# Edge attention: one query product per chunk, issued ahead of the maxima's transposes, and node offsets made on ScalarE

### What is the reference?

```python
src, dst = (edge_index[0], edge_index[1])
ep = ef @ We + be
scores = jnp.einsum('ehd,ehd->eh', q[dst], k[src] + ep[:, None, :]) * scale
scores = scores * ew[:, None]
m = jax.ops.segment_max(scores, dst, num_segments=n)
m = jnp.where(jnp.isfinite(m), m, 0.0)
ex = jnp.exp(scores - m[dst])
s = jax.ops.segment_sum(ex, dst, num_segments=n)
attn = ex / s[dst]
out = jax.ops.segment_sum(attn[:, :, None] * v[src], dst, num_segments=n)
```

### What was edited?

TensorE makes all eight query products of a chunk into four PSUM banks before it signals once, instead of signalling after each half of two banks, and it waits for the whole chunk before to have been read. VectorE multiplies the 128x2048 keys by these queries in one instruction instead of two. In a slot of TensorE `queries(k, 0)` stands in front of `across(k - 1)`. The copy of a pair's window starts (nfc) and the difference negrel, two VectorE instructions, become three ScalarE instructions, placed behind `across_cuts` and in front of `hot_nodes`. `weigh` now waits for the packed edge data itself, and holds the engine at its wait.

```diff
@@ SyncE, window_in
-                    wait(sp, q_ps, 4 * (k - 1) + 2 * u + 2)
+                    wait(sp, q_ps, 2 * (k - 1) + u + 1)
@@ ScalarE
+                def relative(k, r, i):
+                    act.wait_ge(epk_ld[r], 32 * (i + 1))
+                    act.nop(nofuse=True)
+                    nc.scalar.copy(nfc[:, r, :], windows_all[:, bass.ds(4 * k, 4)]).then_inc(nfc_rdy, 1)
+                    act.wait_ge(nfc_rdy, k + 1)
+                    act.nop(nofuse=True)
+                    for u in range(2):
+                        ins = nc.scalar.activation(negrel[:, r, u, :], epk[:, r, u, :, 1], ACT.Identity, bias=nfc[:, r, u:u + 1], scale=-1.0)
+                    ins.then_inc(rel_rdy, 1)
@@ hot_nodes
-                    wait(act, q_ps, 2 * (c - 2) + 2)
+                    wait(act, q_ps, c - 1)
@@ ScalarE, start and slot
+                relative(0, 0, 0)
...
                     if runs(k + 1):
+                        relative(k + 1, after, i + (r + 1) // RING)
                         hot_nodes(k + 1, 0, after)
@@ TensorE, queries
-                    for n in range(2):
-                        wait(pe, q_used, 2 * c + n - 1)
-                        for j in range(CH // 2):
-                            last = nc.tensor.matmul(bank(Q_BANK + 2 * n, 2)[:, j * D:(j + 1) * D], hot_n[u][:, n * (CH // 2) + j, :], q_win[:, u, :], start=True, stop=True)
-                        last.then_inc(q_ps, 1)
+                    wait(pe, q_used, c)
+                    for j in range(CH):
+                        last = nc.tensor.matmul(bank(Q_BANK, 4)[:, j * D:(j + 1) * D], hot_n[u][:, j, :], q_win[:, u, :], start=True, stop=True)
+                    last.then_inc(q_ps, 1)
@@ TensorE, slot
+                    if runs(k):
+                        queries(k, 0)
                     if runs(k - 1):
                         across(k - 1)
                     if runs(k):
-                        queries(k, 0)
                         across_cuts(k)
@@ VectorE, multiply, scores, weigh
-                    for n in range(2):
-                        keys = kv[2 * r + u][:, n * (CH // 2):(n + 1) * (CH // 2), D:2 * D]
-                        dve.wait_ge(q_ps, 2 * c + n + 1)
-                        nc.vector.tensor_tensor(keys, keys, bank(Q_BANK + 2 * n, 2).rearrange("p (j n) -> p j n", j=CH // 2), ALU.mult).then_inc(q_used, 1)
+                    keys = kv[2 * r + u][:, :, D:2 * D]
+                    dve.wait_ge(q_ps, c + 1)
+                    nc.vector.tensor_tensor(keys, keys, bank(Q_BANK, 4).rearrange("p (j n) -> p j n", j=CH), ALU.mult).then_inc(q_used, 1)
...
-                    dve.wait_ge(q_used, 4 * k + 2 * u + 2)
+                    dve.wait_ge(q_used, 2 * k + u + 1)
...
-                def weigh(r):
-                    pairs.wait()
+                def weigh(r, i):
+                    dve.wait_ge(epk_ld[r], 32 * (i + 1))
+                    pairs.wait(hold=True)
@@ VectorE, slot
-                def prepare_pair(k, r, i):
-                    dve.wait_ge(epk_ld[r], 32 * (i + 1))
-                    pairs.step(nc.vector.tensor_copy(nfc[:, r, :], windows_all[:, bass.ds(4 * k, 4)]))
-                    pairs.wait()
-                    nc.vector.tensor_tensor(negrel[:, r, :, :], nfc[:, r, 0:2].unsqueeze(2).to_broadcast([P, 2, CH]), epk[:, r, :, :, 1], ALU.subtract).then_inc(rel_rdy, 1)
...
-                    if runs(k + 1):
-                        prepare_pair(k + 1, after, i + (r + 1) // RING)
```

More of the change, by code:

```diff
@@ L327, in gnn_moe_program @@
         q_used = sem("q_used")
+        nfc_rdy = sem("nfc_rdy")
         rel_rdy = sem("rel_rdy")
@@ L1569, in weigh_values @@
                     nc.vector.tensor_tensor(values, values, weight_ps[:, u, :, :].unsqueeze(3).to_broadcast([P, CH, H, DH]), ALU.mult).then_inc(pv_done, 1)
-                def prepare_pair(k, r, i):
-                    dve.wait_ge(epk_ld[r], 32 * (i + 1))
-                    pairs.step(nc.vector.tensor_copy(nfc[:, r, :], windows_all[:, bass.ds(4 * k, 4)]))
-                    pairs.wait()
-                    nc.vector.tensor_tensor(negrel[:, r, :, :], nfc[:, r, 0:2].unsqueeze(2).to_broadcast([P, 2, CH]), epk[:, r, :, :, 1], ALU.subtract).then_inc(rel_rdy, 1)
-                prepare_pair(0, 0, 0)
                 def slot(k, r, i):
-                    before, after = (r - 1) % RING, (r + 1) % RING
+                    before = (r - 1) % RING
                     if runs(k):
@@ L1601, in slot @@
                         scores(k, 1, r)
-                        weigh(r)
+                        weigh(r, i)
                         group_maxima(k, r)
-                turn_steps = 8 * RING
+                turn_steps = 7 * RING
                 for k in range(RING):
```

### What did one profiled run look like?

One profiled execution on the slowest core, in us unless ns is written; L12 is line 12 of the kernel. 1 busy time (PEld: TensorE's weight loads), 2 busy tenths in 40 slices (PEclk: granted clock), 3 DMA queues, 4 the chain that ended last, 5 costly groups with the idle time before them and its releaser, 6 DMA issues.

```text
span 2333.6 us, 35763 instructions
## 1 busy us (share of the span) xinstructions
PE 2013.3 (86%) x9433; PEld 1628.5 (70%) x9433; DVE 1746.4 (75%) x3123; ACT 1112.8 (48%) x2116; POOL 1150.8 (49%) x1128
## 2 busy tenths in 40 slices
PE   4887788888888888888888869999999769999994
PEld 2555677677776677767676757777777658888883
DVE  5774899999999999999999974666666634444442
ACT  0001677767677777777777742222222123333331
POOL 1112776767666676666766700233333424444442
PEclk8998899999999999999999999999999879999997
DMA  5655888888888888888888821333332234444445
GB/s 176 231 187 192 288 284 263 258 259 262 257 265 253 266 263 256 259 260 263 257 260 262 259 84 57 101 119 127 106 101 86 89 95 74 73 74 73 73 72 139
DMA packets 243491, 427.18 MB, mean 183 GB/s; under 512 B 45183, under 2 KB 151576, under 8 KB 243017
## 3 DMA queue, kind: packets, MB, share of 16 engines
q0 software_dynamic: 86656, 242.19, 36.8%
q1 hardware_dynamic: 154392, 176.87, 24.2%
q10 hardware_dynamic: 2353, 7.04, 0.8%
HBM read 346.04 MB, written 86.34 MB: 185 GB/s over the span
## 4 chain that ended last, share of the span: by engine, by line
PE 47%; DVE 31%; issue 16%; POOL 2%; DMA 1%; DVEq 1%; ACT 0%; POOLq 0%; SPq 0%
PE ps L1268 8%; PE ps L1278 8%; PE ps L1097 8%; DVE arena L1530 7%; PE ps L1209 7%; DVE S L1534 7%; PE ps L1191 7%; DVE arena L1569 6%; DVE arena L1521 5%; PE ps L1176 2%; DVE Mm L1562 2%; PE ps L996 1%; PE ps L1258 1%; DVE Fm L1546 1%; PE ps L1204 1%
## 5 line engine op out<-in xcount | busy, mean ns | idle before, releaser
L756 POOL DMA_INDIRECT arena<-kv_rows,epk x816 | 786.6, 964 | 360.7 <-issue 242.0
L1130 PE MATMUL ps<-arena,hots 128*128 128x264 f32 x1632 | 421.9, 416 | 110.4 <-issue 105.0
L1130 PEld LDWEIGHTS ps<-arena,hots 128*128 128x128 f32 x1632 | 327.2, 206 | 181.9 <-issue 123.4
L1097 PE MATMUL ps<-q_win,hots 128*128 128x256 f32 x1632 | 393.7, 396 | 0.4 <-DVE arena L1530 0.4
L1097 PEld LDWEIGHTS ps<-q_win,hots 128*128 128x128 f32 x1632 | 314.1, 197 | 49.7 <-issue 3.9
L797 POOL DMA_INDIRECT sum_rows<-arena,to_node x112 | 191.8, 1713 | 248.0 <-DVE arena L1833 197.5
L716 POOL TENSOR_TENSOR rs<-ve,half 128x3 f32<-128x3 f32 (+3 forms) x60 | 54.1, 901 | 447.7 <-DVE ve L1642 278.9
L895 ACT ACTIVATE far_e<-iota,negrel 128x128 bf16<-128x128 f32 x816 | 248.8, 389 | 0.0
L1521 DVE TENSOR_TENSOR arena<-arena,ps 128x2048 f32<-128x2048 f32 x102 | 232.0, 2274 | 20.3 <-DMA arena<-kv_rows,epk 17.8
L1530 DVE TENSOR_TENSOR arena<-arena,ps 128x1024 f32<-128x1024 f32 x204 | 240.3, 1216 | 5.9 <-PE ps L1097 5.8
L986 ACT ACTIVATE arena<-ps,b_st 128x256 f32<-128x256 f32 x224 | 106.0, 473 | 272.4 <-PE ps L1268 272.4
(11 more groups left out here) (213 smaller groups left out, 2613.2 us busy)
## 6 DMA issues: line engine op xcount, KB each, us to landing
efb<-in_edge_attr SPq DMA_DIRECT2D x102, 256.0 KB, 4.7
dst_row<-dst SPq DMA_DIRECT2D x102, 256.0 KB, 4.6
arena<-xs_rows SPq DMA_DIRECT2D x56, 260.0 KB, 3.3
acc_rows<-osb SPq DMA_DIRECT2D x102, 132.0 KB
arena<-kv_rows,epk POOLq DMA_INDIRECT x816, 4.5
q_win<-q_rows SPq DMA_DIRECT2D x102, 128.0 KB, 3.6
kv_rows<-early SPq DMA_DIRECT2D x49, 256.0 KB, 2.3
arena<-in_L_ffn_W SPq DMA_DIRECT2D x16, 512.0 KB, 4.5
```

The costliest lines, as they stand in the source:

```text
L756: pool.indirect_dma_start(kv[2 * r + u][:, j, :], None, kv_rows[:, :], bass.IndirectOffsetOnAxis(ap=epk[:, r, u, j, 0:1].bitcast(i32), axi ...
L1097: last = nc.tensor.matmul(bank(Q_BANK + 2 * n, 2)[:, j * D:(j + 1) * D], hot_n[u][:, n * (CH // 2) + j, :], q_win[:, u, :], start=True, st ...
L1130: last = nc.tensor.matmul(bank(SEG_BANK)[:, 0:ACC], hot_e[u][:, j, :], kv[2 * r + u][:, j, 0:ACC], start=j == 0, stop=j == CH - 1)
```

### What were the times without the change?

| | before |
|---|---|
| time, median of 3 | 2333.81 us (2333.72 to 2338.61) |
| profiled execution | 2335.23 us, span 2333.6 us |
| TensorE matmul busy | 2013.3 us (86%) |
| VectorE busy | 1746.4 us (75%) |
| ScalarE busy | 1112.8 us (48%) |
| GpSimd busy | 1150.8 us (49%) |
| VectorE busy from 400 to 1200 us | 192 us of every 200 us |

### What happened to the run time?

The edit saved 0.59% of the run time.

| | before | after |
|---|---|---|
| time, median of 5 | 2334.79 us | 2320.99 us |
| profiled execution, span | 2333.6 us | 2319.3 us |
| VectorE busy | 1746.4 us | 1728.5 us |
| ScalarE busy | 1112.8 us | 1141.4 us |
| mean length of a slot (46 slots) | 22.47 us | 22.19 us |

The ratio of the times is 0.9941, 95% interval 0.9927 to 0.9956: 13.8 us less. The slot, one turn of VectorE's program, is measured from one start of the scan that makes Fm (the running maxima of a pair) to the next one's. 0.28 us in each of about 50 slots are 14 us, so all of the gain lies in the edge pairs.

The account below looks back on a forecast made before the run. The prediction took VectorE to bound the 51 edge pairs: 20 us leaving it, less 13 us for delays from TensorE and ScalarE, gives 7 us, to 2327 us. Range 2314 to 2340 us; chance of faster 0.54.

Parts of the forecast that it names:

- VectorE bounds the pairs, so what leaves it leaves the time: 51 edge pairs: VectorE is busy nearly always, so work leaving it leaves the time, unless another engine sets the slot.
- 0.4 us a pair leave VectorE, 20 us: VectorE, edge pairs: offsets 0.33 us plus single multiply 0.32 us, 0.65 us a pair; 0.4 counted, 20 us over 51 pairs.
- The products ahead of the transposes delay the scan by 0.25 us a pair, 13 us: TensorE: scan begins 0.1 to 0.35 us later; with ScalarE's possible delay, 0.25 us a pair, 13 us, taken off.
- VectorE hardly waits for the products, so nothing is to be had there: VectorE, edge pairs: waits for query products only 5.1 us over 40 pairs; no gain from them entered the sum.
- ScalarE's new instructions can push the second node sums back: ScalarE's three instructions join the chain freeing the node sums' bank; TensorE's second node sums may come a little later.
- The strongest way to the other side, a wait of 0.6 us at the scan, 2344 us: ScalarE's delay and queries ahead of transposes add up: VectorE waits 0.6 us a pair, 51 x 0.2 us lost; slower 0.16.

### Why was the prediction right, and which of its terms were off?

**The main cause.** The gain comes from the node offsets' move from VectorE to ScalarE. That move alone, made in the kernel before together with the held wait in `weigh` that belongs to it, took the time from 2334.85 to 2322.82 us (ratio 0.9948, 0.9935 to 0.9962); the whole change took it from 2334.79 to 2320.99 us (0.9941, 0.9927 to 0.9956). The two intervals overlap almost wholly. With the offsets put back on VectorE and the rest of the change kept, the kernel took 2348.99 us. What the order of the products and the single multiply add to the move, together, can't be told from nothing.

**Where the 0.29 us a slot of that move lie** (a slot is one turn of VectorE's program, 22.47 us before; starts of VectorE's instructions, means of 46 slots). The copy and the difference took 0.18 + 0.11 = 0.29 us. VectorE's waits for the query products, 0.14 us a slot, went as well. Against that stand 0.07 us ahead of the weighing, for the held wait, and 0.07 us behind it, which came with the move and not with the hold: with the hold taken out of the changed kernel these second 0.07 us stayed. Why they came is open. Smaller terms make up the rest. So about half of the gain is work taken off VectorE, and half is waits that nothing in the move was aimed at. They went although the granted clock still fell from 2.4 to 1.2 GHz (1.00 to about 0.5) in stretches of about 3.5 us: in the kernel before 8 of 26 such stretches began in the first chunk's products, which VectorE waits for next, and in the kernel with the offsets moved all 23 lay in the first chunk's node sums, which VectorE doesn't wait for soon. On these levels the Trainium skill agrees ("TensorE: Matmul & The Clock Gate", Part 1): its table of states has two, half rate and full rate. What puts the stretches at one place of the slot or another was not settled; most of the edits tried here moved them.

**Point by point.**

- *VectorE bounds the pairs, so what leaves it leaves the time.* Held for the kernel before, but for the waits for products, and with the offsets' move alone, where VectorE waits for no other engine. It does not hold with the products ahead of the transposes: taking the hold out of weigh in the changed kernel saved VectorE 0.07 us a slot, the wait of the scan that reads the maxima's transposes grew by 0.07 us, and the time stayed (2323.23 us).
- *0.4 us a pair leave VectorE, 20 us.* The prediction counted 0.33 us for the offsets and 0.32 us for the single multiply and took 0.4 us of them. By starts, 0.29 us left with the offsets, 0.09 and 0.065 us at the two multiplies and 0.02 us at the next copy, less 0.07 us for the hold and 0.07 us behind the weighing: 0.32 us. A little too large, and the single multiply was counted at twice what it gave.
- *The products ahead of the transposes delay the scan by 0.25 us a pair, 13 us.* Right: 0.19 to 0.20 us.
- *VectorE hardly waits for the products, so nothing is to be had there.* This was the mis-sized term. The profile before showed 5.1 us in 40 pairs, and I used it as evidence and left it out of the sum. It is 0.14 us a slot, and all of it went: 7 us. 0.32 - 0.2 + 0.14 = 0.26 us in about 50 slots are 13 us; 13.8 were measured and 7 forecast.
- *ScalarE's new instructions can push the second node sums back.* Seen, small: in the changed kernel TensorE waited 3.7 us in all from 400 to 1300 us, some 40 slots, for the bank that ScalarE frees.
- *The strongest way to the other side, a wait of 0.6 us at the scan, 2344 us.* It was closer than it looked. With the new order and the single multiply, but the offsets left on VectorE, the scan waited 0.52 us a slot and the kernel took 2348.99 us; with the order alone changed it took 2349.32 us (1.0069, slower).
- *What was luck.* Where the clock falls was in no term of the sum. In the changed kernel 23 of its 27 low stretches fell in the second chunk's products, for which VectorE's multiply didn't wait. With the offsets put back on VectorE and the rest kept, the clock was low for 242 us from 300 to 1300 us instead of 106, and the kernel was slower than before. That the falls cost the change so little was luck as far as the prediction goes.

**What the sum could not show.** The parts don't add. The new order costs 14 us alone (2349.32 us), all of it in the slots where the clock falls in the first chunk's node sums, and is needed by the single multiply: with the transposes put back ahead of the products, the rest of the change kept, the multiply waited 1.0 us a slot for its eight products and the kernel took 2362.52 us. The move of the offsets is worth 12 us in the old order and 28 us in the new one (2348.99 to 2320.99 us), because there the wait at the scan falls with it, from 0.52 to 0.20 us a slot. The single multiply is probably worth about 6 us given the other two (2327.67 us with two halves again), and together with its order it comes out even.

### What carries over to other kernels?

Before several parts are credited with one gain, run the smallest of them alone: here two instructions moved off the busiest engine did as much as the whole change. An order that lengthens another engine's chain in front of the busiest engine turns later savings into waits, so look, after each step, at which wait has opened (here the scan's). A small wait in the view of groups belongs into the sum: it can go with a change that wasn't aimed at it.

### What did the hardware show that I had not expected?

The clock fell though TensorE was never idle for long: from 400 to 1300 us of the kernel before its longest wait was 2.4 us, and it was busy for 170 to 172 of every 200 us.

```profile
PE ps L1130 <- issue: 83.7, 40, 2.4
PE ps L1113 <- DVE Mm L1547: 47.5, 40, 1.9
```

These are TensorE's waits there (us in all, times, longest), ahead of the first chunk's node sums and of the maxima's transposes. What a fall costs goes by where it lands: 0.87 us of VectorE's time in the first chunk's products of the kernel before, 1.49 us in the node sums with only the order changed, since the products and the transposes follow them without a gap, and nothing in the node sums with only the offsets moved.
